# The order of the two expert products on TensorE, in an attention and mixture-of-experts layer

## The diff under test

In the function slot of the TensorE program the block that multiplies by W1 (tile s-2) moves from behind the product with W2 (tile s-4) and its signal to between the transpose and that product. All waits move with their block. The number of instructions does not change, and no other engine's program is touched.

```diff
                 if s < NSLOT:
                     pe.wait_ge(xs_loaded[s % X_RING], 16 * (s // X_RING + 1))
                     last = nc.tensor.transpose(bank[:, 0:P], xs[s % X_RING][:, 0:D], ident[:, :])
+
+                m = s - H_LAG
+                if 0 <= m < NSLOT:
+                    pe.wait_ge(w1_loaded[m % W_RING], 16 * (m // W_RING + 1))
+                    pe.wait_ge(*freed(("slot", m)))
+                    if m >= 1:
+                        pe.wait_ge(hid_free, m)
+                    for c in range(FC):
+                        up = nc.tensor.matmul(ps_hid[:, c * P:(c + 1) * P], w1_t[m % W_RING][:, c * P:(c + 1) * P],
+                                              xsT[m % T_RING][:, :], start=(c == 0), stop=True, skip_group_check=True)
+                    up.then_inc(hid_full, 1)
+
                 m = s - LAG
                 if m >= 0:
                     pe.wait_ge(w2_loaded[m % W_RING], 16 * (m // W_RING + 1))
...
                                                 w2_t[m % W_RING][:, c * P:(c + 1) * P], start=(c == 0 and s >= NSLOT),
                                                 stop=(c == FC - 1), skip_group_check=True)
                 last.then_inc(misc_full, 1)
-
-                m = s - H_LAG
-                if 0 <= m < NSLOT:
-                    pe.wait_ge(w1_loaded[m % W_RING], 16 * (m // W_RING + 1))
-                    pe.wait_ge(*freed(("slot", m)))
-                    if m >= 1:
-                        pe.wait_ge(hid_free, m)
-                    for c in range(FC):
-                        last = nc.tensor.matmul(ps_hid[:, c * P:(c + 1) * P], w1_t[m % W_RING][:, c * P:(c + 1) * P],
-                                                xsT[m % T_RING][:, :], start=(c == 0), stop=True, skip_group_check=True)
-                    last.then_inc(hid_full, 1)
```

## What the kernel has to compute

```python
x = L0_attn_x
xn = _layernorm(x, axis=-1)
x = x + _L0_attn_ref(xn, w_q, w_k, w_v, w_o) + _L0_ffn_ref(xn, Wr, br, W1, b1, W2, b2, gamma, beta)
# attention
scores = jnp.einsum('bqhd,bkhd->bhqk', q, k) / np.sqrt(HEAD_DIM)
scores = jnp.tanh(scores / CAP) * CAP
scores = jnp.where(causal[None, None], scores, -jnp.inf)
y = jnp.einsum('bhqk,bkhd->bqhd', jax.nn.softmax(scores, axis=-1), v)
# expert layer
top_v, top_i = jax.lax.top_k(logits, 2)
h = jax.nn.relu(jnp.einsum('bsd,efd->bsef', tgt, W1) + b1)
o = jnp.einsum('bsef,edf->bsed', h, W2) + b2
tgt2 = jnp.einsum('bsed,bse->bsd', o, router_w)
return _layer_norm(tgt + tgt2, gamma, beta)
```

## Where the time went without the edit

| | us |
|---|---|
| time, median of 3 runs (944.57 to 947.31) | 946.97 |
| the profiled execution's time | 945.75 |
| its span in the profile | 944.0 |
| TensorE matmuls busy | 767.2 (81%) |
| ScalarE busy | 758.0 (80%) |
| VectorE busy | 707.9 (75%) |
| GpSimd busy | 470.8 (50%) |
| mean granted clock of TensorE | 0.912 |

### One profiled run, no edit

One profiled execution on the slowest core, in us unless ns is written; L12 is line 12 of the kernel. 1 busy time (PEld: TensorE's weight loads), 2 busy tenths in 40 slices (PEclk: granted clock), 3 DMA queues, 4 the chain that ended last, 5 costly groups with the idle time before them and its releaser, 6 DMA issues.

```text
span 944.0 us, 20686 instructions
## 1 busy us (share of the span) xinstructions
PE 767.2 (81%) x7024; PEld 531.7 (56%) x7024; DVE 707.9 (75%) x2067; ACT 758.0 (80%) x1068; POOL 470.8 (50%) x629
## 2 busy tenths in 40 slices
PE   2566589878977779998899998989999899885753
PEld 2422256656655456776676666666677676662221
DVE  6798868868557476766878789684858879779686
ACT  3378768768979678887899999989989979687890
POOL 1028843348878863443457757564434435334220
PEclk9567789889989899999999999999999999897795
DMA  6991143435555555554575757766576757660221
GB/s 169 385 293 39 40 124 94 123 87 169 155 164 166 160 146 155 153 151 128 152 214 167 233 150 222 203 183 182 156 213 202 217 175 238 182 184 9 68 67 45
DMA packets 107640, 150.17 MB, mean 159 GB/s; under 512 B 15424, under 2 KB 60608, under 8 KB 107536
## 3 DMA queue, kind: packets, MB, share of 16 engines
q1 hardware_dynamic: 98672, 130.61, 48.2%
q0 software_dynamic: 8864, 18.24, 5.4%
HBM read 115.68 MB, written 37.85 MB: 163 GB/s over the span
## 4 chain that ended last, share of the span: by engine, by line
PE 30%; DVE 19%; POOL 17%; ACT 15%; issue 10%; DMA 6%; SPq 4%; DVEq 0%; ACTq 0%; POOLq 0%
POOL rows_in L591 10%; PE ps_hid L843 7%; ACT probs L621 6%; PE ps_misc L831 6%; PE ps_y L710 5%; ACT probs L629 5%; POOL probs L568 4%; ACT hT L655 4%; PE ps_score L695 3%; POOL rows_out L599 3%; SPq L430 2%; PE ps_misc L718 2%; PE ps_misc L770 2%; PE ps_misc L825 2%; DMA rows_in<-xn_half,slot_i 2%
## 5 line engine op out<-in xcount | busy, mean ns | idle before, releaser
L621 ACT ACTIVATE probs<-ps_score 128x1024 f32<-128x1024 f32 x320 | 325.9, 1058 | 61.6 <-PE ps_score L695 56.5
L568 POOL TENSOR_SCALAR_AFFINE_SELECT probs<-probs 128x512 f32<-128x512 f32 (+1 forms) x320 | 181.7, 593 | 255.2 <-ACT probs L629 254.6
L629 ACT ACTIVATE probs<-probs 128x2048 f32<-128x2048 f32 (+1 forms) x128 | 302.9, 2366 | 1.5
L655 ACT ACTIVATE hT<-ps_hid,w_t 128x128 f32<-128x128 f32 x596 | 174.4, 402 | 81.0 <-PE ps_hid L843 80.4
L599 POOL DMA_INDIRECT rows_out<-o_row,xs x149 | 151.4, 1016 | 138.3 <-DVE o_row L1170 109.9
L710 PE MATMUL ps_y<-probs,v_aug 128*32 128x512 f32 (+3 forms) x2048 | 180.6, 474 | 34.0 <-POOL probs L568 34.0
L843 PE MATMUL ps_hid<-xsT,w_t 128*128 128x128 f32 x1192 | 167.3, 286 | 10.8 <-ACT hT L655 5.9
L831 PE MATMUL ps_misc<-w_t,hT 128*128 128x128 f32 x1192 | 166.5, 285 | 2.6 <-DVE o_row L1166 2.6
L831 PEld LDWEIGHTS ps_misc<-w_t,hT 128*128 128x128 f32 x1192 | 159.3, 206 | 3.6 <-DVE o_row L1166 3.1
L843 PEld LDWEIGHTS ps_hid<-xsT,w_t 128*128 128x128 f32 x1192 | 153.5, 201 | 13.5 <-issue 8.8
L695 PE MATMUL ps_score<-qT,kT 64*128 64x512 bf16 (+3 forms) x1024 | 119.1, 314 | 48.3 <-ACT probs L621 42.9
(11 more groups left out here) (125 smaller groups left out, 858.6 us busy)
## 6 DMA issues: line engine op xcount, KB each, us to landing
w_t<-w_b SPq DMA_DIRECT2D x149, 320.0 KB
w_t<-w_b SPq DMA_DIRECT2D x149, 258.0 KB, 2.9
rows_in<-probs SPq DMA_DIRECT2D x18, 580.5 KB, 8.2
xs<-rows_in SPq DMA_DIRECT2D x149, 64.5 KB, 2.9
space<-rows_out SPq DMA_DIRECT2D x16, 512.0 KB, 4.8
x_res<-in_x SPq DMA_DIRECT2D x16, 256.0 KB, 3.8
out<-xn_half SPq DMA_DIRECT2D x16, 256.0 KB, 2.6
rows_out<-o_row,xs POOLq DMA_INDIRECT x149
```

What stands on the lines that cost most here:

```text
L568: nc.gpsimd.affine_select(out=part, in_=part, compare_op=ALU.is_ge, fill=0.0, base=0, pattern=[[0, n] for n in part.shape[1:-1]] + [[1, P] ...
L621: nc.scalar.activation(probs[g % 2][:, k * SLOT:(k + 1) * SLOT], ps_score[(SLOTS * g + k) % 2][:, :], ACT.Tanh, scale=1.0 / (CAP * HD ** 0 ...
L629: nc.scalar.activation(v, v, ACT.Exp, scale=CAP).then_inc(exp_done, 1)
L655: last = nc.scalar.activation(hT[m % T_RING][:, c * P:(c + 1) * P], ps_hid[:, c * P:(c + 1) * P], ACT.Relu, bias=w1_t[m % W_RING][:, F + c ...
```

## A guess before measuring

TensorE (81% busy) and ScalarE (80%) hold each other up in turns, neither bounding alone. 947 - 13 + 4 + 6 = 944 us, likeliest 943 because the relus' result also comes forward for W2; range 928 to 962 us.

## Measured

Change in run time: +0.99%.

| | before | changed |
|---|---|---|
| time, median of 10 runs each, us | 943.23 (939.12 to 947.31) | 953.02 (948.13 to 956.78) |
| ratio, 95% interval | | 1.0099 [1.0071, 1.0128] |
| span of the profiled execution, us | 944.0 | 946.4 |
| TensorE, VectorE, ScalarE busy, us | 767.2, 707.9, 758.0 | 770.6, 705.8, 761.1 |
| mean granted clock | 0.912 | 0.912 |

The change made the kernel slower by 1.0%, some 9 us. The profiled executions lie only 2.4 us apart, because the changed kernel's was the fastest of its ten (948.13 us), so the two traces show which waits moved, and the price is taken from the timed runs. The granted clock is the same in both.

What follows compares the result with a forecast made beforehand.

Steps and rivals of the forecast that it cites:

- ScalarE's gain: Relus wait less for W1: at most 52 us in 59 places, a quarter reaching TensorE through earlier tanh or mask, 13 us gained.
- The wait for the hidden bank: On TensorE, W1 ahead of W2 waits for the previous part's relus: some 45 us exposed, a tenth counted, 4 us lost.
- ScalarE is behind anyway: Claim that most of TensorE's some 45 us of hidden-bank waits fall where ScalarE already lags, so only 4 us count.
- VectorE's later start: VectorE takes the part's bank after W2, 0.89 us later: up to 59 us more idle, a tenth counted, 6 us lost.
- The rival named in the prediction: Hidden-bank waits and VectorE's later start cost a third of their sizes, 15 + 20 us, against 13 gained: about 965; slower 0.35.
- 149 parts with both products: The prediction's count of the parts in which W1 would now run ahead of W2.

## Looking back

### Why the prediction was wrong: the costs of the order were more than twice what it counted

The prediction said that the kernel would go from 947 to 943 us: 13 us gained because ScalarE gets W1's product earlier, 4 us lost because TensorE waits for the hidden bank (ps_hid, which the relus must have emptied) ahead of W2, 6 us lost because VectorE gets its bank later, and 1 us more gained because the relus' result comes forward for W2. The kernel became slower, 1.0099 [1.0071, 1.0128] of before, 943.23 to 953.02 us. The time lies inside the range, 928 to 962 us, but the kernel moved the other way.

**The main cause.** Putting W1 first puts two delays on the path of W2 and VectorE that together cost 2.5%, and gives back 1.5% by starting ScalarE earlier. Measured without moving a product: with W1's waits ahead of W2 and the signal that VectorE's bank is full 0.67 us later the kernel took 1.0251 [1.0199, 1.0304] of before, 24 us of 942.65 us. The changed kernel has those waits and W1's product in front as well, and stands at 1.0099. The difference, 0.0251 - 0.0099 = 1.5%, is the gain, 14 us (an estimate; the two intervals leave 9 to 20 us), and what is left of the costs is the 1.0% that was measured.

**ScalarE's gain: near in size, in part by luck.** Predicted 13 us, a quarter of 52 us with no reason given for the quarter; measured about 14 us as the difference just given. With ScalarE told of W1 0.67 us later, the changed kernel took 1.0179 of before, so about half of the gain (0.8 of 1.5 points) is shown to come through ScalarE. The path was only partly the predicted one, an earlier tanh or mask. ScalarE's wait for W1 fell by 32 us, and 30 us came up in front of the scores (56.5 to 86.5 us); what counts is that TensorE waits less for tanh (42.9 to 24.7 us) and that the earlier relus free the hidden bank earlier. The prediction left this second way out. It shows in TensorE's wait for them: 27.9 us where only the waits were moved, 10.5 us where the product was moved too. So the 14 us hold a relief that the prediction's 13 us did not.

**The wait for the hidden bank: the step that failed.** The prediction took some 45 us of exposed waits, said that most of them lie where ScalarE is behind anyway, and counted a tenth, 4 us. With W1's waits alone moved ahead of W2 the kernel took 1.0208 [1.0159, 1.0256] of before, 20 us; moved on top of the late signal for VectorE they cost 14 us more (1.0251 of before against 1.0101 with the late signal alone). The exposure was overestimated, for TensorE's wait for the relus rose by 22 us (5.9 to 27.9), but what was lost is about as large as that wait and not a tenth of it. "ScalarE is behind anyway" did not hold as a reason: W2 stands in that wait, and with it what follows on TensorE, the next scores and the next W1, so ScalarE gets its own work later, and its wait for W1 grew from 80.4 to 100.6 us in the same kernel. Moving the product forward as well takes most of the wait away again (27.9 to 10.5 us), since the relus that it brings forward are the ones the next part waits for.

**VectorE's later start: right in kind, its size not told apart.** Predicted 6 us, a tenth of at most 59 us more idle time. VectorE's idle time ahead of the parts grew by 57 us (78.6 to 135.8), close to that bound. With W2 left in front and the signal alone 0.67 us later it grew by 51 us (to 129.3), and the kernel took 1.0101 [1.0050, 1.0151] of before, 9.5 us, a fifth of the 51 us; the interval leaves 5 to 14 us, and the predicted 6 us lie in it. The way it goes through was not in the prediction. VectorE walks the list of work in its order and does long pieces of attention between the parts. Idle for a late signal, it starts those pieces later, comes late to a later part, and TensorE finds the bank not returned. In the changed kernel, up to 628 us:

```profile
609.71 0.29 DVE L1163 COPY xsT<-ps_misc 128x128 f32<-128x128 f32 x1 [1.57 <-PE ps_misc L843]
...
623.48 1.06 PE L843 MATMUL ps_misc<-w_t,hT 128*128 128x128 f32 x8
...
624.66 1.17 DVE L1004 CAST part<-qk_a 128x640 bf16<-128x640 f32 x1
...
625.87 1.50 DVE L1006 TENSOR_TENSOR qk_b<-qk_a,part 128x640 f32<-128x640 f32 x1
627.29 0.28 DVE L1163 COPY xsT<-ps_misc 128x128 f32<-128x128 f32 x1
627.49 0.27 DVE L1167 TENSOR_TENSOR o_row<-ps_misc,w_t 128x128 f32<-128x128 f32 x1
...
627.82 0.33 PE L825 MATMUL ps_misc<-ident,xs 128*128 128x128 f32 x1 [2.09 <-DVE o_row L1167]
```

The copy of the first line in the kernel before:

```profile
610.89 0.29 DVE L1162 COPY xsT<-ps_misc 128x128 f32<-128x128 f32 x1 [0.67 <-PE ps_misc L831]
```

That copy waited 0.90 us longer for W2 in the changed kernel, and behind it VectorE works without a pause of over 0.15 us until it reaches the bank of this part. W2 ended at 624.54, VectorE began the cast at 624.66 and came to the bank 2.6 us later, and TensorE stood for 2.09 us. The late signal is not all of it: the cast and the subtraction behind it took 1.17 and 1.50 us here and 0.49 and 0.83 us in the kernel before, 1.35 us more (see the last section). Few such places make the sum: the wait of the transpose for VectorE's bank is 14.7 us in 9 places (5.2 us in 5 before).

**The rival named in the prediction** (both costs going through at a third of their sizes, 15 and 20 us, against the same gain, about 965 us) had the right sign and the right two costs. Its own terms sum to 947 - 13 + 15 + 20 = 969 us and not 965. It was too pessimistic: the costs were 24 us together and not 35 us. They may overlap (1.0% and 2.1% alone, 2.5% together), but the intervals do not settle it; what speaks for it is that TensorE's wait for VectorE's bank was 11.7 us with the late signal alone and 4.5 us with both, as if a TensorE that waits for the relus gave VectorE the time to return it. The prediction's 149 parts with both products are 147, which changes nothing in its sum.

**What stays open.** How the last 1.0% divides between the late bank and what is left of the hidden bank's wait. The late signal alone gives all of it (1.0101), and the gain is about as large as what the moved waits add on top (1.0251 - 1.0101 = 1.5%), which fits a reading in which the late bank is what remains. But the two costs may overlap, the slower cast and subtraction of the example are in the late bank too, and no run took the late bank away from the changed kernel: VectorE can have the bank earlier only if W2's product ends earlier. Splitting VectorE's wait, so that it copies the transposed rows while W2 still writes the other half of the same bank, wasn't tried.

### What to carry to other kernels

When a block of matmuls moves ahead of another, its waits move too and stand in front of work that doesn't need them. Price those waits and the later signal of the block that was overtaken by themselves before the gain: each can be put alone into the old order. Here, with TensorE and ScalarE both some 80% busy, a new wait of TensorE of 22 us came with a loss of 20 us, while 51 us more idle time on a third engine, 75% busy, came with a loss of 9.5 us (5 to 14). The earlier start of a consumer is worth little where it only waits for its next work instead: of ScalarE's waits 32 us went in one place and 30 us came in the next.

### What the runs showed of the hardware

Two of VectorE's pieces of attention are often slower while GpSimd's mask runs, a cast of 128x640 from f32 to bf16 (L1004) and the subtraction behind it (L1006). In the changed kernel's trace the cast takes 0.48 to 0.49 us in the 8 of its 16 places that no mask overlaps, 0.58 to 1.17 us in the 4 where a mask runs for more than half of it, and took 1.17 us at 624.66. The subtraction takes 0.82 to 0.83 us in the 7 of 16 that no mask overlaps, 0.90 us or more in the other 9, and 1.50 us at 625.87. An overlap does not always slow them: in the kernel before 2 of 8 subtractions with a mask beside them kept 0.82 us. GpSimd ran three masks in that stretch of the changed kernel:

```profile
624.75 1.94 POOL L568 TENSOR_SCALAR_AFFINE_SELECT probs<-probs 128x512 f32<-128x512 f32 x3
```

In the kernel before, the same pair took 0.49 and 0.83 us (at 626.69 and 627.22), and the masks began only at 628.10. In the changed kernel the masks came 3.4 us earlier and the cast only 2.0 us earlier, so that they meet here; over the whole kernel VectorE's busy time didn't grow (707.9 and 705.8 us), so it is a matter of places and not of the sum. The Trainium skill, page "GPSIMD Engine Reference", section "1. Specifications", says that GpSimd shares its SBUF interfaces with VectorE and that VectorE's instructions in a two-port mode or with two inputs in SBUF contend. By that page the subtraction, which has two inputs in SBUF, can be slowed, and this trace agrees with 1.50 us instead of 0.83 us. The cast has one input, and no run here shows in which mode it ran; it took 1.17 us instead of 0.49 us, and the two together lost 1.35 us.
